# A quantization scale broadcast on chip, and the channel loop taken two blocks at a time

### What does this kernel compute?

```python
def act_quant(x):
    scale = 127.0 / jnp.clip(jnp.max(jnp.abs(x), axis=-1, keepdims=True), 1e-05)
    return jnp.clip(jnp.round(x * scale), -128, 127) / scale
...
h = bit_linear(x, w1)                     # 1024 -> 4096, both sides quantized
h = depthwise_conv1d(h.transpose(0, 2, 1), conv_w, conv_b)
h = h.transpose(0, 2, 1)
h = jax.nn.silu(h)
return bit_linear(h, w2)                  # 4096 -> 1024, both sides quantized
...
x = _layernorm(x + _L0_ffn_ref(x, ...), axis=-1)
```

### What was edited?

The scale row no longer goes to DRAM and back by two GpSimd transfers. A matmul with `esel` (ones in its first row, zeros elsewhere) copies the row to all partitions in PSUM, and VectorE copies it into `s2bc8` and then doubles it there three times. The channel loop goes over pairs of blocks: the matmuls of two blocks, the convolution tails of two earlier blocks, one wait for both matmul groups, the two scalings, and the two ScalarE steps. The DRAM row and the two semaphores go.

```diff
@@ -789,15 +783,12 @@
             ng = min(NQG, HC - g0)
             FD = ng * T1
             s28 = s2bc8[:, 0:FD]
-            if g0 == 0:
-                p.wait("vector", s2sems[i % 2], s2_ld[i])
             p.op("vector", lambda v, g0=g0, ng=ng, FD=FD, s28=s28: v.tensor_tensor(
                 out=zscr[:, 0:FD],
                 in0=_ap(ubuf, g0 * T1W2 + 1,
                         [[HC * T1W2, 128], [T1W2, ng], [1, T1]]),
                 in1=s28, op=ALU.mult), inc=vv)
             ev_z = vv.n
-            lastA_ev[i] = ev_z
             p.wait("scalar", vv, ev_z)
             if g0 // NQG >= 1:
                 p.wait("scalar", vv, lad[(i, g0 // NQG - 1)])
...
@@ -864,52 +855,58 @@
             ev_f1bc = vv.n
             p.wait("tensor", vv, ev_f1bc)
             p.wait("tensor", ldsems[par], ld_cnt[i])
-            for hc in range(HC):
-                bank = (ps_a, ps_b, ps_s[0], ps_s[1])[hc % 4]
-                cpar = hc % 2
-                if i >= 1 and hc % NQG == 0:
-                    emit_quant_A(i - 1, hc)
-                if i >= 1 and hc % NQG == NQG // 2:
-                    emit_quant_B(i - 1, hc - NQG // 2)
-                if hc >= 4:
-                    p.wait("tensor", vv, ev_u[(i, hc - 4)])
-                elif i >= 1:
-                    p.wait("tensor", vv, ev_u[(i - 1, HC - 4 + hc)])
-                for dc in range(DC):
-                    p.op("tensor", lambda t, hc=hc, dc=dc, bank=bank, par=par,
-                         lo=lo, hi=hi, w0=w0, W=W: t.matmul(
-                        bank[:, 0:W],
-                        tw[:, dc * H + hc * 128: dc * H + hc * 128 + 128],
-                        xqF[:, (par * DC + dc) * WW + (lo - w0):
-                            (par * DC + dc) * WW + (hi - w0)],
-                        start=(dc == 0), stop=(dc == DC - 1)),
-                        inc=(mm if dc == DC - 1 else None))
-                if hc == HC - 1:
-                    mm_after_u[i] = mm.n
+            for hp in range(HC // 2):
+                hc0 = 2 * hp
+                if i >= 1 and hc0 % NQG == 0:
+                    emit_quant_A(i - 1, hc0)
+                if i >= 1 and hc0 % NQG == NQG // 2:
+                    emit_quant_B(i - 1, hc0 - NQG // 2)
+                for hc in (hc0, hc0 + 1):
+                    bank = (ps_a, ps_b, ps_s[0], ps_s[1])[hc % 4]
+                    if hc >= 4:
+                        p.wait("tensor", vv, ev_u[(i, hc - 4)])
+                    elif i >= 1:
+                        p.wait("tensor", vv, ev_u[(i - 1, HC - 4 + hc)])
+                    for dc in range(DC):
+                        p.op("tensor", lambda t, hc=hc, dc=dc, bank=bank,
+                             par=par, lo=lo, hi=hi, w0=w0, W=W: t.matmul(
+                            bank[:, 0:W],
+                            tw[:, dc * H + hc * 128: dc * H + hc * 128 + 128],
+                            xqF[:, (par * DC + dc) * WW + (lo - w0):
+                                (par * DC + dc) * WW + (hi - w0)],
+                            start=(dc == 0), stop=(dc == DC - 1)),
+                            inc=(mm if dc == DC - 1 else None))
+                    if hc == HC - 1:
+                        mm_after_u[i] = mm.n
+                for hc in (hc0 - 3, hc0 - 2):
+                    if hc >= 0:
+                        emit_conv_tail(i, hc)
                 p.wait("vector", mm, mm.n)
-                p.op("vector", lambda v, hc=hc, bank=bank, off=off, W=W,
-                     fb_s=fb_s: v.tensor_tensor(
-                    out=ubuf[:, hc * T1W2 + off: hc * T1W2 + off + W],
-                    in0=bank[:, 0:W],
-                    in1=f1bc[:, fb_s + off:fb_s + off + W], op=ALU.mult),
-                    inc=vv)
-                ev_u[(i, hc)] = vv.n
-                if off == 1:
-                    p.op("vector", lambda v, hc=hc: v.memset(
-                        ubuf[:, hc * T1W2:hc * T1W2 + 1], 0.0))
-                if off + W < T1W2:
-                    p.op("vector", lambda v, hc=hc: v.memset(
-                        ubuf[:, hc * T1W2 + off + W:hc * T1W2 + T1W2], 0.0))
-                p.wait("scalar", vv, ev_u[(i, hc)])
-                p.op("scalar", lambda sc, hc=hc: sc.activation(
-                    out=vt1[:, (hc % 4) * T1W2:(hc % 4) * T1W2 + T1],
-                    in_=ubuf[:, hc * T1W2 + 1:hc * T1W2 + 1 + T1],
-                    func=AF.Identity,
-                    scale=cwcol[:, 3 * hc + 1:3 * hc + 2],
-                    bias=cbcol[:, hc:hc + 1]), inc=ssm)
-                ss_vt1[(i, hc)] = ssm.n
-                if hc >= 3:
-                    emit_conv_tail(i, hc - 3)
+                for hc in (hc0, hc0 + 1):
+                    bank = (ps_a, ps_b, ps_s[0], ps_s[1])[hc % 4]
+                    p.op("vector", lambda v, hc=hc, bank=bank, off=off, W=W,
+                         fb_s=fb_s: v.tensor_tensor(
+                        out=ubuf[:, hc * T1W2 + off: hc * T1W2 + off + W],
+                        in0=bank[:, 0:W],
+                        in1=f1bc[:, fb_s + off:fb_s + off + W], op=ALU.mult),
+                        inc=vv)
+                    ev_u[(i, hc)] = vv.n
+                    if off == 1:
+                        p.op("vector", lambda v, hc=hc: v.memset(
+                            ubuf[:, hc * T1W2:hc * T1W2 + 1], 0.0))
+                    if off + W < T1W2:
+                        p.op("vector", lambda v, hc=hc: v.memset(
+                            ubuf[:, hc * T1W2 + off + W:hc * T1W2 + T1W2],
+                            0.0))
+                for hc in (hc0, hc0 + 1):
+                    p.wait("scalar", vv, ev_u[(i, hc)])
+                    p.op("scalar", lambda sc, hc=hc: sc.activation(
+                        out=vt1[:, (hc % 4) * T1W2:(hc % 4) * T1W2 + T1],
+                        in_=ubuf[:, hc * T1W2 + 1:hc * T1W2 + 1 + T1],
+                        func=AF.Identity,
+                        scale=cwcol[:, 3 * hc + 1:3 * hc + 2],
+                        bias=cbcol[:, hc:hc + 1]), inc=ssm)
+                    ss_vt1[(i, hc)] = ssm.n
             for tl in range(HC - 3, HC):
                 emit_conv_tail(i, tl)
             if i >= 1:
...
@@ -955,26 +952,23 @@
                     cols[:, 3 + j:4 + j], identf[:], start=True, stop=True),
                     inc=(mm if j == NSB1 - 1 else None))
             p.wait("vector", mm, mm.n)
-            if i >= 1:
-                p.wait("vector", s2sems[(i - 1) % 2], s2_ld[i - 1])
             p.op("vector", lambda v: v.tensor_copy(
                 out=rowbuf[0:1, 0:T1], in_=ps_d[0:1, 0:T1]), inc=vv)
             ev_row = vv.n
-            sem = s2sems[i % 2]
-            if i >= 2:
-                p.wait("gpsimd", sem, s2_ld[i - 2])
-            p.wait("gpsimd", vv, ev_row)
-            p.op("gpsimd", lambda g, i=i: g.dma_start(
-                out=s2row[i % 2:i % 2 + 1, 0:T1], in_=rowbuf[0:1, 0:T1]),
-                inc=sem, k=16)
-            p.wait("gpsimd", sem, sem.n)
-            if i >= 1:
-                p.wait("gpsimd", vv, lastA_ev[i - 1])
-            p.op("gpsimd", lambda g, i=i: g.dma_start(
-                out=_ap(s2bc8, 0, [[NQG * T1, 128], [T1, NQG], [1, T1]]),
-                in_=_ap(s2row.tensor, (i % 2) * T1,
-                        [[0, 128], [0, NQG], [1, T1]])), inc=sem, k=16)
-            s2_ld[i] = sem.n
+            p.wait("tensor", vv, ev_row)
+            p.op("tensor", lambda t: t.matmul(
+                ps_d[:, 0:T1], esel[:], rowbuf[:, 0:T1], start=True, stop=True),
+                inc=mm)
+            p.wait("vector", mm, mm.n)
+            p.op("vector", lambda v: v.tensor_copy(
+                out=s2bc8[:, 0:T1], in_=ps_d[:, 0:T1]), inc=vv)
+            w = T1
+            while w < NQG * T1:
+                cw2 = min(w, NQG * T1 - w)
+                p.op("vector", lambda v, w=w, cw2=cw2: v.tensor_copy(
+                    out=s2bc8[:, w:w + cw2], in_=s2bc8[:, 0:cw2]))
+                w += cw2
+            p.op("vector", lambda v: v.engine_nop(), inc=vv)
         for g0 in range(0, HC, NQG):
             emit_quant_A(NT1 - 1, g0)
             emit_quant_B(NT1 - 1, g0)
```

More of the change, by code:

```diff
@@ L117, in build_program @@
     vrow_d = nc.dram_tensor("vrow_d", [1, D], F32, kind="Internal").ap()
-    s2row = nc.dram_tensor("s2row", [2, T1], F32, kind="Internal").ap()
     if debug:
@@ L174, in build_program @@
     gg = Sem(E(nc.semaphore("gg")))
-    sA = Sem(E(nc.semaphore("sA")))
-    sB = Sem(E(nc.semaphore("sB")))
     p = PB(nc, "P0")
@@ L738, in build_program @@
         ld_cnt = {}
-        s2_ld = {}
-        lastA_ev = {}
-        s2sems = (sA, sB)
         def emit_loads(i):
@@ L1082, in build_program @@
     p.wait("gpsimd", dG, dG.n)
-    p.wait("gpsimd", sA, sA.n)
-    p.wait("gpsimd", sB, sB.n)
     p.run()
```

### What does the profiler show before the change?

The page is one execution under the profiler, slowest core; times in us unless marked ns, Lnnn a source line. Parts: engine busy times, 40 slices in busy tenths (PEclk is TensorE's granted clock), DMA queues, the critical chain, the costliest instruction groups (busy, mean ns, idle before and its releaser), DMA issues. The chain is left out here.

```text
span 5166.2 us, 34905 instructions; the slowest of 8 cores (5021.2 to 5166.2 us)
## 1 busy us (share of the span) xinstructions
PE 1828.7 (35%) x8468; PEld 923.6 (18%) x8468; DVE 3252.2 (63%) x4458; ACT 967.7 (19%) x1773; POOL 48.7 (1%) x84
## 2 busy tenths in 40 slices
PE   0056433355332032322232232223232332205999
PEld 0022111121110021211121121112111121102444
DVE  3213688533888668666866686678667867675343
ACT  2200222101222022212222131223121322200111
POOL 0000000000000000000000000000000000000000
PEclk9988666687666566656665666666665666557999
DMA  5511611012111410122012201211121011125443
GB/s 172 146 29 57 92 47 51 31 17 76 51 49 39 147 15 22 9 30 30 22 9 30 30 20 11 30 27 22 13 30 30 21 11 25 25 85 170 148 159 106
DMA packets 194127, 275.73 MB, mean 53 GB/s; under 512 B 64258, under 2 KB 132098, under 8 KB 191876
## 3 DMA queue, kind: packets, MB, share of 16 engines
q1 hardware_dynamic: 163716, 197.95, 12.6%
q0 software_dynamic: 11776, 33.58, 8.1%
q10 hardware_dynamic: 18432, 41.97, 2.2%
HBM read 205.25 MB, written 75.54 MB: 54 GB/s over the span
## 5 line engine op out<-in xcount | busy, mean ns | idle before, releaser
L880 PE MATMUL ps_a<-xqF,tw 128*128 128x258 bf16 (+1 forms) x1024 | 228.2, 398 | 1315.9 <-DVE ubuf L891 1112.3
L904 ACT ACTIVATE vt<-ubuf,cbcol,cwcol 128x256 f32<-128x256 f32 x512 | 307.7, 601 | 901.5 <-DVE ubuf L891 870.7
L595 PE MATMUL ps_s<-kf,qf 128*128 128x512 bf16 x1024 | 290.7, 454 | 509.5 <-ACT disc L613 507.1
L794 DVE TENSOR_TENSOR zscr<-ubuf,s2bc 128x2048 f32<-128x2048 f32 x64 | 146.7, 2292 | 413.0 <-DMA s2bc<-s2row 408.1
L880 PEld LDWEIGHTS ps_a<-xqF,tw 128*128 128x128 bf16 x1024 | 127.8, 134 | 1397.5 <-issue 1352.4
L880 PE MATMUL ps_s<-xqF,tw 128*128 128x258 bf16 (+1 forms) x2048 | 316.3, 309 | 52.5 <-DVE ubuf L891 49.3
L828 DVE TENSOR_TENSOR accb<-accb,rbuf 128x2048 bf16<-128x2048 bf16 x256 | 313.6, 1225 | 19.4 <-issue 0.4
L806 ACT ACTIVATE iqq<-zscr,c 128x2048 int32<-128x2048 f32 x64 | 128.1, 2002 | 954.2 <-DVE zscr L794 954.2
L765 DVE SCALAR_TENSOR_TENSOR vt<-ubuf,cwcol,vt 128x256 f32<-128x256 f32 x512 | 248.3, 485 | 90.1 <-issue 54.5
L772 DVE SCALAR_TENSOR_TENSOR vt<-ubuf,cwcol,vt 128x256 f32<-128x256 f32 x512 | 248.3, 485 | 39.0 <-issue 0.9
L1046 PE MATMUL ps_c<-tw,hq 128*128 128x512 bf16 x512 | 195.0, 381 | 219.1 <-DMA hq<-hqs 219.1
(11 more groups left out here) (135 smaller groups left out, 2954.1 us busy)
## 6 DMA issues: line engine op xcount, KB each, us to landing
hqs<-hqst SPq DMA_DIRECT2D x16, 2048.0 KB, 8.8
wstage<-w1T SPq DMA_DIRECT2D x8, 2048.0 KB, 7.9
wstage<-w2T SPq DMA_DIRECT2D x32, 512.0 KB, 3.6
xres<-x_tm SPq DMA_DIRECT2D x32, 512.0 KB, 3.3
x1s<-x1t ACTq DMA_DIRECT2D x32, 512.0 KB, 8.4
qstage<-w1T SPq DMA_DIRECT2D x8, 2048.0 KB, 9.0
s2bc<-s2row POOLq DMA_DIRECT2D x16, 1024.0 KB, 23.3
qstage<-w2T SPq DMA_DIRECT2D x32, 512.0 KB, 3.3
```

What stands on the lines that cost most here:

```text
L595: t.matmul(ps_s[kb][:, 0:KBW], qf[:, dc * S + qcol: dc * S + qcol + 128], kf[:, dc * S + kb * KBW: dc * S + (kb + 1) * KBW], start=(dc == ...
L794: p.op("vector", lambda v, g0=g0, ng=ng, FD=FD, s28=s28: v.tensor_tensor(out=zscr[:, 0:FD], in0=_ap(ubuf, g0 * T1W2 + 1, [[HC * T1W2, 128] ...
L880: lo=lo, hi=hi, w0=w0, W=W: t.matmul(bank[:, 0:W], tw[:, dc * H + hc * 128: dc * H + hc * 128 + 128], xqF[:, (par * DC + dc) * WW + (lo - w0):
L904: p.op("scalar", lambda sc, hc=hc: sc.activation(out=vt1[:, (hc % 4) * T1W2:(hc % 4) * T1W2 + T1], in_=ubuf[:, hc * T1W2 + 1:hc * T1W2 + 1 ...
```

### How fast was the old version?

| what | us |
|---|---|
| time, median of two runs | 5160.97 (5128.83 and 5193.1) |
| the profiled execution, its own time | 5167.75 |
| span of its slowest core | 5166.2 |
| spans of the eight cores | 5021.2 to 5166.2 |
| VectorE busy | 3252.2 (63% of the span) |
| TensorE matmuls busy | 1828.7 (35%) |
| ScalarE busy | 967.7 (19%) |

### What did the forecast say?

VectorE was taken to bound the first feed-forward stage except at tile ends. A gain of 24.4 us less about 3 gave net 21.5 us, 16 times 345 us, plus about 20 us from pairing: 4,795 us, from 4,710 to 4,880.

### What happened to the run time?

Run time went down by 6.6%.

| what | before | after |
|---|---|---|
| median, us | 5187.12 (10 runs, 5128.83 to 5223.67) | 4822.9 (11 runs, 4818.69 to 4868.41) |
| ratio | | 0.9336, 95% interval 0.9301 to 0.9371 |
| spans of the eight cores in the profiled run, us | 5021.2 to 5166.2 | 4817.7 to 4831.7 |
| VectorE busy, us | 3252.2 (63%) | 3280.9 (68%) |

The kernel is 6.6% faster by the ratio and 364.2 us (7.0%) by the medians: the ratio and its interval are worked out from the fast runs alone, the medians are of all runs. The two profiled spans differ by less, 334.5 us: that of before lies 21 us under its median and that of after 9 us above, and on the slowest core of after the last stage, which the change doesn't touch, took some 27 us longer than on the slowest core of before (the matmuls into `ps_d` began over 456 us, 4351.4 to 4807.5, against 429, 4712.5 to 5141.6).

A forecast was written before the change was run, and what follows sets the result against it.

The forecast's parts named there:

- What bounds the stage: First feed-forward stage: VectorE's conv and quantize work runs almost without a gap, except at each of the 16 tile ends.
- the pairing: Before the PSUM scaling: every second wait goes, half of each 0.16 us gap, 1.3 us a tile, about 20 us in all.
- The wait removed: At each tile end: VectorE's multiply waits for the scale from DRAM, 29.1 us in the tile shown, 413.0 us over the kernel.
- The chain put in its place: At each tile end: matmul, PSUM copy and three SBUF copies, 3.5 us; with 1 us of next-tile preparation about 4.7.
- What comes back at the tile start: TensorE no longer runs four groups ahead during the wait; VectorE must wait for the first pairs, about 3 us per tile.
- ScalarE's half should have landed by then: In the channel loop: conv steps come one pair later, so ScalarE's half should be ready; no size of its own given.
- The strongest case against: Two-group wait finds TensorE unready in all 256 pairs, 1.5 us each: some 385 us return, time stays near 5,180 us.

### Why was the prediction right?

**The main cause.** The kernel after takes 4822.9 us instead of 5187.12 because VectorE no longer waits for one transfer at each of the 16 tile ends. That wait was 413.0 us on the slowest core, 6.0 after. With the on-chip broadcast alone, and the channel loop as before, the kernel took 4848.04 us; with the paired loop alone 5188.16, beside 5177.23 for the kernel before. The transfer was slow for its source: it read one row of 1 KB 1,024 times. With the same megabyte read from spread addresses of a weight matrix (the true scale is then left out) it landed in 5.0 us instead of 23.3, and the kernel, still with the DMA, took 4875.78 us.

**What bounds the stage.** The prediction named VectorE, almost without a gap except at the tile ends. That held. In the 145.5 us from the first multiply of one tile before to the end of that tile it was busy for 123.4 us (third of the figures after the length), TensorE for 43.9 and ScalarE for 40.6:

```profile
2445.60:2591.10 145.50, 43.91 (x232) 27.20 (x232) 123.43 (x157) 40.60 (x68) 0.00 (x0) 0.63 0.07 20
```

And each core's span less its DMA wait was 4742 to 4760 us before, while the spans were 145 us apart: the wait set the cores apart, and the slowest core's wait set the time.

**The sum.** The forecast was 4,795 us (range 4,710 to 4,880) from a base of 5161, so some 365 us less. 4822.9 us were measured, 28 above it, 26 of these because the base came out at 5187 over ten runs; the difference was 364.2 by the medians, 350 by the tile period of the profiles, and some 344 by the ratio (0.0664 of 5187). The forecast was 22.8 us a tile, 21.5 for the wait and 1.3 for the pairing; 21.9 were measured by the tile period. That the sum is so near is in part luck, since two of its terms were wrong in opposite directions:

- The wait removed was taken from one tile, 29.1 us from the end of the row copy to the multiply. That tile was longer than the mean: its DMA wait was 28.1 us, and 413.0 us over 16 tiles is 25.8 (on this core it fell from 29.6 us in the first tile to 21.6 in the last). This made the gain about 2.3 us a tile too large.
- The chain put in its place with the next tile's preparation was set at 4.7 us. It takes 4.7 in the mean of 15 tiles, counted from the same point (the end of the row copy); the three copies take 1.56 us against an estimate of 1.5. The parts that the prediction named for it, 3.5 and 1, add up to 4.5, and 24.4 less 3 is 21.4, not 21.5; neither slip weighs here.
- What comes back at the tile start was set at 3 us a tile. VectorE's waits for TensorE ahead of the scalings grew from 11.2 us to 31.6 in all, 1.3 us a tile. The first groups don't have to be waited out in full, since VectorE's first multiply of 2.29 us runs beside them. This error of 1.7 us offset most of the first.

**The pairing.** The prediction gave it 20 us, half a gap of 0.16 us for every second wait. Beside the on-chip broadcast it is worth that: the tile period went from 153.0 to 151.8 us, 20 us over 16 tiles, though not by the sum that the prediction made. The gaps ahead of the scaling fell from 70.4 us to 37.1 and the waits for TensorE there from 44.7 to 31.6, while ahead of the first convolution step on VectorE the gaps grew from 55.1 to 69.0 and the waits for ScalarE from 7.6 to 13.2. And alone it gave nothing, and the step that failed is the sentence that ScalarE's half should have landed by then. With the pairs alone the gaps ahead of the scaling fell by 35.7 us, but those ahead of the convolution step grew by 13.3, and that step waited 34.5 us for ScalarE instead of 14.6; the two took back nearly all of it. The wait lies at the tile starts: ScalarE did its 2.00 us of quantization first, and VectorE, already through with the first pair, waited 1.5 to 1.9 us at each of 15 tile starts. After the whole change this wait is 13.2 us in all, no more than before: at the tile starts VectorE is held by TensorE first (1.68 us in the tile that begins at 2323.36), and ScalarE's quantization is further along by then.

**The strongest case against** had VectorE wait for TensorE in each of the 256 pairs, for some 385 us. It waited 24 times for the second group of a pair, 29.9 us in all; 24.0 us of that at the starts of 15 tiles, 1.3 to 2.0 us each. That TensorE gets ahead in the 13.7 us that the second part of the quantization takes VectorE in each eight blocks is the likely reason; no run leaves that part out.

**What the transfer should have cost.** The Trainium skill's page "DMA: Bandwidth & Descriptors", in "Anatomy of one DMA — SWDGE (gpsimd) path", fits a transfer from GpSimd as about 2.0 us and its bytes over 436 KB per us; an estimate by it is 4.4 us for this megabyte. The runs with spread addresses, at 5.0 us in stretches of 8 KB and 6.3 us in stretches of 1 KB, are 0.6 and 1.9 us above it. The kernel before, at medians of 15.2 to 23.3 us by core, is 10.8 to 18.9 us above it, so here the measurement decides: the fit doesn't cover a source that is read over and over.

### What carries over to other kernels?

When a row has to reach all partitions, look at what the transfer reads, not only at its size: 1,024 reads of one kilobyte took 15 to 27 us, one such read per partition 3.1 to 3.4 us (medians by core), and a matmul with a row of ones with its copies 3.9 us (2323.36 to 2327.29, the row copy included) without any DMA. Judge the wait by the slowest core and by the mean over the tiles, not by one tile. And where the work behind a removed wait had been hidden in it, here TensorE's first groups, subtract what of it comes out (here 1.3 us of a wait of 25.8).

### What did the runs show of the hardware that had not been expected?

The repeated read is slow by pairs of cores. In the profiled run of before, the waits were 400 and 408 us on cores 0 and 1, 279 and 280 on 2 and 3, 351 and 345 on 4 and 5, 370 and 378 on 6 and 7. With the pairs alone it was cores 2 and 3 that were slowest (413 and 421 us) and 0 and 1 fastest (367 and 359). The order changes from run to run of one kernel too: of two runs of the kernel before on one chip, cores 0 and 1 were slowest in the one (5155 and 5166 us) and 2 and 3 fastest (5062 and 5078), and in the other 2 and 3 were slowest (5168 and 5176). So it is no fixed property of a pair. With a second transfer of 128 KB, one read per partition, the waits of all cores agree within 4.1 us. The Trainium skill's page "HBM Reference" says in its opening lines that the memory is shared between pairs of cores; the trace agrees in so far as the cores of a pair go together. What in the memory slows the repeated read, and why the pairs change places, no run here shows.

So the change also evened out the cores: their spans were 145 us apart before (5021.2 to 5166.2) and 14 after (4817.7 to 4831.7).
